# A causal selection on GpSimd over 128 partitions instead of 68

## The diff under test

The in-place selection of the near tile is issued on all 128 partitions of its slot. The partitions 68 to 127 hold zeros, and the pattern (keep where query minus partition is at least zero, with 68 queries) writes zeros there again. Nothing else is changed.

```diff
@@ -1207,7 +1207,7 @@
             value = known(pool, exp_near.count(c, i + 1))
             pool.wait_ge(const_done.sem, CONSTS)
             pool.wait_ge(exp_near.sem, value)
-            tile = e_near[0:KEYS[1], i % E_SLOTS, :, :]
+            tile = e_near[:, i % E_SLOTS, :, :]
             pool.affine_select(out=tile, in_=tile, compare_op=ALU.is_ge, fill=0.0, base=0,
                                pattern=[[0, 4], [1, KEYS[1]]], channel_multiplier=-1).then_inc(masked_done.sem, 1)
```

## The computation

```python
h = _L0_tok_ref(x, L0_tok_W)                                   # patches @ W: (64, 196, 256)
h = h + _L0_attn_ref(_layernorm(h), ...)
h = h + _L0_ffn_ref(_layernorm(h), ...)                        # binarised weights, exact gelu
...
# in _L0_attn_ref, t = 196, H = 16, DH = 16
scores = jnp.einsum('bhqd,bhkd->bhqk', q, k) * scale
causal = jnp.tril(jnp.ones((t, t), dtype=bool))
scores = jnp.where(causal[None, None], scores, -jnp.inf)
att = jax.nn.softmax(scores, axis=-1)
y = jnp.einsum('bhqk,bhkd->bhqd', att, v)
```

## The kernel as it stood

| what | before |
|---|---|
| time, median of 3 runs (lowest to highest) | 1892.31 us (1890.21 to 1894.03) |
| profiled execution: its time, its span | 1896.68 us, 1894.3 us |
| granted TensorE clock, mean | 0.971 |
| PE, DVE busy | 1674.9 us (88%), 1586.1 us (84%) |
| ACT, POOL busy | 977.8 us (52%), 616.1 us (33%) |
| selection of the far tile, 256 times | 184.9 us, 722 ns each |
| selection of the near tile, 256 times | 203.9 us, 796 ns each |

### Profiler output for the unedited kernel

The page is one execution under the profiler, slowest core; times in us unless marked ns, Lnnn a source line. Parts: engine busy times, 40 slices in busy tenths (PEclk is TensorE's granted clock), DMA queues, the critical chain, the costliest instruction groups (busy, mean ns, idle before and its releaser), DMA issues.

```text
span 1894.3 us, 49096 instructions
## 1 busy us (share of the span) xinstructions
PE 1674.9 (88%) x16544; PEld 1515.6 (80%) x16544; DVE 1586.1 (84%) x3270; ACT 977.8 (52%) x1917; POOL 616.1 (33%) x647
## 2 busy tenths in 40 slices
PE   5668999999999999999999999999999999999774
PEld 5657888888888888888888888888888888888664
DVE  5667888889888988898899888988988888889853
ACT  0223556555545665555556655555665455555541
POOL 1223234333323442333234333322443333232210
PEclk9878999999999999999999999999999999999987
DMA  5223333232333323223333232233323223322201
GB/s 193 73 64 90 105 96 93 73 89 79 91 104 95 94 77 96 80 81 98 104 92 90 79 92 82 83 104 104 88 77 94 86 78 96 104 70 72 75 25 32
DMA packets 163663, 165.57 MB, mean 87 GB/s; under 512 B 30910, under 2 KB 158496, under 8 KB 158752
## 3 DMA queue, kind: packets, MB, share of 16 engines
q1 hardware_dynamic: 163616, 164.94, 29.7%
HBM read 59.31 MB, written 13.65 MB: 39 GB/s over the span
## 4 chain that ended last, share of the span: by engine, by line
DVE 25%; SPq 25%; PE 21%; DMA 16%; issue 9%; ACT 1%; DVEq 0%; POOL 0%; POOLq 0%; ACTq 0%
SPq L434 22%; DMA g<-shares 7%; PE dense L698 6%; DMA k_stack<-part 5%; DMA shares<-sums 4%; DVE qk L1061 4%; DVE turned L1057 3%; DVE part L1070 3%; DVE part L1076 2%; PE score L582 2%; DVE qk L1072 2%; PE far L582 2%; DVE part L1074 2%; SPq L412 2%; DVE qk L1056 2%
## 5 line engine op out<-in xcount | busy, mean ns | idle before, releaser
L1205 POOL TENSOR_SCALAR_AFFINE_SELECT e_far<-e_far 128x512 f32<-128x512 f32 x256 | 184.9, 722 | 623.0 <-ACT e_far L863 622.0
L495 PE MATMUL dense<-tok_hi,x_hi 128*98 128x256 f32 x768 | 223.4, 291 | 29.9 <-DVE h L1010 20.3
L1197 POOL TENSOR_TENSOR x_lo<-x_raw,x_hi 128x1176 fp32r<-128x1176 f32 x62 | 173.3, 2815 | 223.4 <-ACT x_hi L802 223.4
L1025 DVE TENSOR_REDUCE negmax<-score 98x2 f32<-98x392 f32 (+1 forms) x384 | 202.4, 554 | 30.8 <-PE score L582 29.8
L495 PE MATMUL dense<-tok_hi,x_lo 128*98 128x256 f32 x768 | 217.1, 283 | 0.0
L495 PE MATMUL dense<-tok_lo,x_hi 128*98 128x256 f32 x768 | 216.8, 282 | 0.0
L698 PE MATMUL dense<-g_hi,sign 128*128 128x392 f32 x512 | 215.9, 422 | 0.2
L1025 DVE TENSOR_REDUCE negmax<-far 98x2 f32<-98x392 f32 (+1 forms) x384 | 201.4, 558 | 10.5 <-PE far L582 6.8
L863 ACT ACTIVATE e_far<-far 128x392 f32<-128x392 f32 x352 | 166.3, 501 | 82.1 <-PE far L614 82.1
L1211 POOL TENSOR_SCALAR_AFFINE_SELECT e_near<-e_near 68x272 f32<-68x272 f32 x256 | 203.9, 796 | 0.0
L873 ACT ACTIVATE xn<-dense,b,alpha 128x392 f32<-128x392 f32 x64 | 43.3, 677 | 284.2 <-PE dense L698 284.2
(11 more groups left out here) (168 smaller groups left out, 5006.6 us busy)
## 6 DMA issues: line engine op xcount, KB each, us to landing
x_raw<-x_in SPq DMA_DIRECT2D x32, 1176.0 KB, 5.3
q_stack<-part SPq DMA_DIRECT2D x384, 98.0 KB
k_stack<-part SPq DMA_DIRECT2D x384, 98.0 KB
g<-o_sums SPq DMA_DIRECT2D x256, 49.0 KB, 2.2
g<-shares SPq DMA_DIRECT2D x128, 98.0 KB
y_out<-h SPq DMA_DIRECT2D x32, 392.0 KB
sums<-o_sums SPq DMA_DIRECT2D x128, 6.1 KB, 1.9
q_stack<-guard SPq DMA_DIRECT2D x96, 12.2 KB, 2.7
```

The lines of the kernel that those rows point to most:

```text
L495: mm = pe.matmul(dense[t // 2][0:Q, (t % 2) * D:(t % 2 + 1) * D], a[:, k, t * Q:(t + 1) * Q], b[:, k, :], start=(i == 0), stop=(i == len(s ...
L1025: dve.tensor_reduce(negmax[:, heads, 2 * image + qt], max_banks[f % 4][0:Q, 0:count * keys].rearrange("q (h k) -> q h k", h=count), AX.X, ...
L1197: pool.tensor_tensor(x_lo[:, at, :], x_raw[:, at, :], seen(x_hi[:, at, :]), ALU.subtract).then_inc(x_lo_done.sem, 1)
L1205: pool.affine_select(out=tile, in_=tile, compare_op=ALU.is_ge, fill=0.0, base=0, pattern=[[0, 4], [1, P]], channel_multiplier=-1).then_inc ...
```

## Timing with the edit

The kernel needs nearly the same time, 0.3% more.

| | before | with the change |
|---|---|---|
| median of 11 runs each (lowest to highest) | 1892.65 us (1887.84 to 1896.15) | 1897.26 us (1894.62 to 1903.78) |
| ratio to before, 95% interval | | 1.003 (1.0017 to 1.0044) |
| profiled execution: its time, its span | 1896.68 us, 1894.3 us | 1900.72 us, 1898.3 us |
| DVE busy | 1586.1 us | 1504.2 us |
| POOL busy | 616.1 us | 679.5 us |

The kernel became 4.6 us slower, by the medians; that is little, but the interval of the ratio lies above 1. The changed instruction did not become slower; its unchanged neighbour did. These are the two selections in the page after, costliest groups: busy us and mean ns behind the bar.

A forecast was written before the change was run, and what follows sets the result against it. The prediction saw the chain that ended last shared by DVE, the queue engine issuing stack transfers, PE and the transfers, with GpSimd at 0%. Its sum was 1892.3 + 0 us, predicted as 1892 us, range 1884 to 1899.

The forecast's parts named there:

- The cost of the selection itself: Near select on GpSimd: 0.43 us estimated with 128 partitions too, so a change of 0.00 us per select.
- The number of instructions and waits: Whole kernel: no wait, no order and no count changes.
- GpSimd and DVE hinder each other: Beside the other engine, one near select took 1.16 us instead of 0.43, the q and k cast 1.65 against 0.57.
- the DVE work concerned lay on the chain that ended last: The DVE work slowed beside GpSimd, such as the cast of q and k parts, lies on that chain.
- this contention goes by how long each instruction holds the memory: GpSimd beside DVE: contention follows memory holding time, which partitions do not change; 0 us added to 1892.3.
- GpSimd does not set the end: Chain that ended last: POOL has 0% of the span; near selection holds up only weighing matmuls, 14.5 us in 44 waits.
- the way to a slower kernel: Four split operations in each of 31 chunks: interference grows with partitions, adding 59 us, 1951 us; chance of slower 0.11.
- the way to a faster kernel: Near's odd 68 partitions cause its delays; full ones free DVE chain, 1870 us; chance of over 0.2% faster 0.17.
- near selections lost far more time than far ones: GpSimd beside DVE: near loses far more to DVE than far does; no row isolates the cause.

## Looking back

### Why the prediction was wrong, though its range held

The forecast was 1892 us, within 0.2% of before, with 0.11 for slower. Measured was 1897.26 us, a ratio of 1.003 (1.0017 to 1.0044). Below, a far selection is GpSimd's masking of the first 128 keys, a near one that of the last 68 keys, which the change widens; they alternate.

**What held.** The cost of the selection itself does not depend on its partitions: in the last chunk, where DVE is idle, it took 0.43 us on 68 and 0.43 us on 128. The number of instructions and waits stayed as it was. It also held that GpSimd and DVE hinder each other in the middle of each chunk, and that the DVE work concerned lay on the chain that ended last.

**The step that failed** was the sentence that this contention goes by how long each instruction holds the memory, which the partitions do not change; from it the forecast put the change in contention at 0. The undisturbed length of a selection did not change, but who goes next did. With 68 partitions, a far selection right behind a near one was delayed in 37 of 209 cases, so a DVE instruction could stand outside while whole selections passed: 57 of the 128 casts of q and k had at least one whole selection between their start and end, and one that took 1.65 us, against 0.57 alone, had two. With 128 partitions 187 of 216 were delayed, and no cast had a whole selection in it: DVE mostly gets in after each. Over the run DVE was busy 81.9 us less (1586.1 to 1504.2) and the far selections, which the change does not touch, 66.3 us more (184.9 to 251.2).

**What decides it is whether the last block of 16 partitions has work.** With the near selection over 112 partitions the kernel took 1889.51 us (1.0009 of before, 0.9996 to 1.0021) and the far selection 706 ns. Over 113 it took 1898.89 us (1.0057, 1.0036 to 1.0077) and 976 ns. The Trainium skill, page "GPSIMD Engine Reference", section "2.1 Instruction dispatch", says that each core of GpSimd serves 16 partitions and starts on the next instruction as soon as its own share is finished. The step between 112 and 113 agrees with that: a core without rows in the near selection may go straight on to the far one. It is not proof. With the far selection over 112 and the near over 128, in one execution of a kernel that leaves part of the far mask out, near selections stayed delayed (767 ns against 787), where the same reasoning, mirrored, had wanted them free. So the step is shown, and why an empty block keeps DVE out after near and not after far is open.

**The main cause of the slower kernel** is that the selections end later and PE, which is busy 88% of the span, waits for them before it weighs the values: 60.1 us in all instead of 14.5. The faster DVE chain gave back most of it: PE waited 29.2 us less for the stacks of the next chunk and 20.3 us less for the residual sums before its token matmuls, but 15.6 us more for row maxima. All waits of PE together rose by 5.0 us, from 210.0 to 215.0. The forecast had reasoned that GpSimd does not set the end, by its 0% of the chain that ended last; with the change that chain ran through PE for 62% of the span instead of 21%, and GpSimd had 5% of it. TensorE's granted clock also fell to half five times between 200 and 1700 us of the run, each time behind a pair of such waits, and twice in the kernel before. That takes away 10.3 instead of 3.4 us of full-speed time, by an estimate from the granted clock; how much of the 4.6 us it is, no run separates. Letting the weighing wait for the near selection only before its near matmuls, with 128 partitions kept, brought 1883.14 us (0.9968 of before, 0.9955 to 0.998), with the waits at 31.6 us and the selections as long as before that edit. The same edit with 68 partitions brought nothing (1890.63 us, 1.0013, 1.0 to 1.0026). So the same 60 partitions cost 4.6 us where PE stands right behind the selections, and bring 7.5 us where it does not.

**The rivals that the forecast named.** It named as the way to a slower kernel that the interference with DVE grows with the partitions; it shrank instead, the two casts of the parts going from 58.7 + 63.0 us to 46.9 + 49.3. It named as the way to a faster kernel that the delays of the near selection come from its 68 partitions, and that full ones would free some of the DVE chain, for 1870 us or so. The delays stayed (796 to 787 ns), and only the selection behind changed; but the DVE chain was freed, as that way had it, and the gain was spent on PE's waits for the selections. The forecast saw that near selections lost far more time than far ones, and did not ask why, of two selections in a row, it was nearly always the same one that was delayed.

That 1897.26 us still lies in the stated range of 1884 to 1899 is luck more than reckoning. Two effects that the forecast had at nothing mostly cancel: 45.6 us more waits for selections, and a DVE chain that made other waits shorter.

### What to carry to other kernels

Where two engines take turns on a shared resource, a change that leaves an instruction's own time alone can still change who comes next; compare the mean of the neighbours with their undisturbed duration, and look at pairs in the timeline. A GpSimd instruction that leaves its last block of 16 partitions empty (112 here) or touches it (113) is a lever on that order, worth a run in each direction. Before judging such a lever, see which of the two engines PE waits for: splitting one wait turned 128 partitions from 4.6 us slower into the fastest kernel of this study. And look at the granted clock behind added waits of PE: it fell behind some pairs of waits of under 1 us here.

### What the runs showed of the hardware that was not expected

- One partition more, 112 to 113, in a selection moved the kernel by 9.4 us and the mean of the selection behind it from 706 to 976 ns; 68 and 112 behave alike, and so do 113 and 128.
- A selection costs the same on 68, 112, 113 and 128 partitions when DVE is idle: 0.42 to 0.43 us for 272 elements.
- The order in which GpSimd and DVE alternate is not symmetric: an empty last block in the near selection (272 elements) mostly kept DVE out after it (37 of 209 far ones delayed), one in the far selection (512 elements) did not (199 of 256 near ones delayed).
- TensorE's granted clock fell to its lower level, mostly for about 3.5 us, five times between 200 and 1700 us with 128 partitions, behind pairs of waits of 0.69 to 0.88 us about 2 us apart, and 21 other such pairs passed without a fall. With 68 partitions it fell twice, behind single waits of 1.6 and 2.0 us.
